# State-space stage and first mixture of experts: first half of the mixture begun early, and eight B products made by TensorE

## The diff under test

In steps 17, 19, ... 31 the B product no longer comes from VectorE. B (token by state) and dt*x (token by channel) of the second half are made in transposed form once, at steps 13 and 15. For each converted step ScalarE scales the identity by a column of B into four 128x128 diagonals, and TensorE multiplies the transposed dt*x by them into the PSUM banks that held the decays; the decays of these steps go to SBUF instead. The B row of these steps is no longer spread. Behind step 31 VectorE takes the statistics of the first half and normalises it between the gating of the two channel groups; TensorE transposes it ahead of the last projection and makes five first products behind it, into banks 0 to 4; ScalarE loads the square-root function ahead and copies the transposed half. The mixture's block then handles only the second half's normalising, whose transposed copy is made by VectorE, and the logits come right behind it.

```diff
+def layer_norm_divided(nc, dve, step, t, piece, x, xc, stats, s_deviation, s_normed):
+
+    dve.wait_ge(s_deviation, piece + 1)
+    step(nc.vector.reciprocal(stats[:, t, 2], stats[:, t, 2]))
+    for k in range(t.start, t.stop):
+        i = nc.vector.tensor_scalar(xc[:, k, :], x[:, k, :], stats[:, k, 0:1], stats[:, k, 2:3], ALU.subtract, ALU.mult)
+    i.then_inc(s_normed, 1)
...
+    bT = sb("bT", [P, CT, N_STATE])
+    dtxT = sb("dtxT", [P, HALVES, CT, P])
+    diag = sb("diag", [P, 2, CT, P])
+    decays = sb("decays", [P, HALVES, CH])
...
+    MADE = list(range(SECOND + 1, STEPS, 2))
+    SCALED = [g for g in range(STEPS) if g not in MADE]
+    scaled_before = lambda g: sum(b < g for b in SCALED)
...
                 if g == AHEAD:
                     act.wait_ge(s_gate_raw, NCH * HALVES)
                 elif g:
-                    before = g - 2 if g == AHEAD + 1 else g - 1
+                    before = g - 2 if g in MADE or g == AHEAD + 1 else g - 1
                     act.wait_ge(s_h, before * HALVES + e + 1)
                 act.wait_ge(s_dt, n * HALVES + e + 1)
-                nc.scalar.activation(decay_bank(g, e), dt[:, n, e, :], ACT.Exp, scale=neg_a[:, e, it:it + 1]).then_inc(s_abar, 1)
+                nc.scalar.activation(decays[:, e, :] if g in MADE else decay_bank(g, e), dt[:, n, e, :], ACT.Exp, scale=neg_a[:, e, it:it + 1]).then_inc(s_abar, 1)
+
+        def diagonals(g):
+
+            k, it = MADE.index(g), g % N_STATE
+            act.wait_ge(s_bT_sb, 1)
+            if k >= 2:
+                act.wait_ge(s_made, (k - 1) * HALVES)
+            for b in range(CT):
+                nc.scalar.activation(diag[:, k % 2, b, :], c["ident"][:, :], ACT.Copy, scale=bT[:, b, it:it + 1]).then_inc(s_diag_b, 1)
...
+            if g + 2 in MADE:
+                diagonals(g + 2)
...
+            elif g == 13:
+                act.wait_ge(s_bT, 1)
+                nc.scalar.activation(bT[:, :, :].rearrange("p b n -> p (b n)"), free_bank[0][:, 0:CT * N_STATE], ACT.Copy).then_inc(s_bT_sb, 1)
+            elif g == 15:
+                for e in range(HALVES):
+                    act.wait_ge(s_dtxT, e + 1)
+                    nc.scalar.activation(dtxT[:, e, :, :].rearrange("p b q -> p (b q)"), free_bank[e], ACT.Copy).then_inc(s_dtxT_sb, 1)
...
+        nc.scalar.activation(unused[:, 0:1], unused[:, 1:2], ACT.Sqrt)
+        begin.scalar(act)
...
-            dve.wait_ge(s_brow, g + 1)
+            dve.wait_ge(s_brow, scaled_before(g) + 1)
...
-                dve.wait_ge(s_dbx, g + 1)
+                if g in MADE:
+                    dve.wait_ge(s_made, MADE.index(g) * HALVES + e + 1)
+                else:
+                    dve.wait_ge(s_dbx, scaled_before(g) + 1)
                 if n:
 
                     dve.wait_ge(s_hc, (g - N_STATE) * HALVES + e + 1)
                 start = carry[:, it, e:e + 1] if n else 0.0
-                nc.vector.tensor_tensor_scan(h[:, g % BUFS, e, :], decay_bank(g, e), dbx[:, g % 2, e, :], start, ALU.mult, ALU.add).then_inc(s_h, 1)
-
-        def gated(n):
-
-            for e in range(HALVES):
-                dve.wait_ge(s_red, ((n + 1) * N_STATE - 1) * HALVES + e + 1)
-                dve.wait_ge(s_gate, n * HALVES + e + 1)
-                nc.vector.tensor_tensor(yg[:, n, e, :], gate[:, n, e, :], y_bank[e], ALU.mult).then_inc(s_yg, 1)
+                by, of = (decays[:, e, :], abar_bank[e]) if g in MADE else (decay_bank(g, e), dbx[:, g % 2, e, :])
+                nc.vector.tensor_tensor_scan(h[:, g % BUFS, e, :], by, of, start, ALU.mult, ALU.add).then_inc(s_h, 1)
+
+        def gated(n, e):
+
+            dve.wait_ge(s_red, ((n + 1) * N_STATE - 1) * HALVES + e + 1)
+            dve.wait_ge(s_gate, n * HALVES + e + 1)
+            nc.vector.tensor_tensor(yg[:, n, e, :], gate[:, n, e, :], y_bank[e], ALU.mult).then_inc(s_yg, 1)
...
-            scaled_input(g)
+            if g not in MADE:
+                scaled_input(g)
...
-        gated(1)
+        dve.wait_ge(s_added, 1)
+        begin.statistics(dve)
+        gated(1, 0)
+        begin.normalised(dve)
+        gated(1, 1)
         add_output(1)
...
+        def turned_b(n):
+
+            pe.wait_ge(s_dt, HALVES * (n + 1))
+            for b in range(CT):
+                for e in range(HALVES):
+                    i = nc.tensor.matmul(free_bank[0][:, b * N_STATE:(b + 1) * N_STATE], xs[:, n, e, b * P:(b + 1) * P], rbcT[:, e, R_DT:R_DT + N_STATE],
+                                         start=e == 0, stop=e == HALVES - 1)
+            i.then_inc(s_bT, 1)
+
+        def turned_dtx(n):
+
+            pe.wait_ge(s_dtx, n + 1)
+            pe.wait_ge(s_bT_sb, 1)
+            for e in range(HALVES):
+                for b in range(CT):
+                    i = nc.tensor.transpose(free_bank[e][:, b * P:(b + 1) * P], dtx[:, n, e, b * P:(b + 1) * P], ident[:, :])
+                i.then_inc(s_dtxT, 1)
+
+        def scaled_by_diagonals(g):
+
+            k = MADE.index(g)
+            pe.wait_ge(s_dtxT_sb, HALVES)
+            pe.wait_ge(s_diag_b, CT * (k + 1))
+            for e in range(HALVES):
+                pe.wait_ge(s_h, (g - 1) * HALVES + e + 1)
+                for b in range(CT):
+                    i = nc.tensor.matmul(abar_bank[e][:, b * P:(b + 1) * P], dtxT[:, e, b, :], diag[:, k % 2, b, :], start=True, stop=True)
+                i.then_inc(s_made, 1)
...
+            if g + 1 in SCALED:
+                b_row(g + 1)
             if g + 1 < STEPS:
-                b_row(g + 1)
                 c_row(g + 1)
...
+            if g + 1 in MADE:
+                scaled_by_diagonals(g + 1)
...
+            elif g == 13:
+                turned_b(1)
+            elif g == 15:
+                turned_dtx(1)
...
+        pe.wait_ge(s_added, 1)
+        begin.transposes(pe)
         project(1, range(CT))
+        pe.wait_ge(s_h, STEPS * HALVES)
+        pe.wait_ge(s_crow_sb, STEPS)
+        begin.products(pe)
...
+BEGUN = 5
...
-    for n in range(1, chunks):
-        order += [("first", 0), ("xT", n), ("first", 1), ("first", 2)]
+    if chunks > 1:
+        order += [("first", i) for i in range(BEGUN)] + [("xT", 1)]
     order.append(("logits", 0))
...
+    def bank_of(i):
+
+        return bank[i][:, 0:chunk] if begin and i < BEGUN else h_bank[i % H_BANKS]
+
+    def user_before(i):
+
+        return (i % H_BANKS if i < BEGUN + H_BANKS else i - H_BANKS) if begin else i - H_BANKS
+
+    def transposes(pe, n):
+
+        pe.wait_ge(s_xn, n + 1)
+        for t in range(CT):
+            i = nc.tensor.transpose(xT_bank[n][:, t * P:(t + 1) * P], xn[:, n * CT + t, :], c["ident"][:, :])
+        i.then_inc(s_xT, 1)
+
+    def first(pe, i):
+
+        n, u = divmod(i, UNITS)
+        pe.wait_ge(s_xT_sb, n + 1)
+        if i >= (BEGUN if begin else H_BANKS):
+            pe.wait_ge(s_a, user_before(i) + 1)
+        nc.tensor.matmul(bank_of(i), w["w1"][:, u, :], xT[:, n * chunk:(n + 1) * chunk], start=True, stop=True).then_inc(s_h, 1)
+
+    def copy_turned(act, n):
+
+        act.wait_ge(s_xT, n + 1)
+        nc.scalar.activation(xT[:, n * chunk:(n + 1) * chunk], xT_bank[n], ACT.Copy).then_inc(s_xT_sb, 1)
+
+    if begin:
+        first_step = []
+
+        def begin_statistics(dve):
+
+            first_step.append(Steps(dve, s_step))
+            layer_norm_statistics(nc, dve, first_step[0], tiles_of(0, chunks, tiles), x, raw, stats, s_variance)
+
+        def begin_normalised(dve):
+
+            layer_norm_divided(nc, dve, first_step[0], tiles_of(0, chunks, tiles), 0, x, xn, stats, s_deviation, s_xn)
+
+        def begin_scalar(act):
+
+            act.wait_ge(s_w, loaded)
+            layer_norm_on_scalar(nc, act, 0, chunks, tiles, stats, s_variance, s_deviation)
+            copy_turned(act, 0)
+
+        def begin_products(pe):
+
+            pe.wait_ge(s_w, loaded)
+            for i in range(BEGUN):
+                first(pe, i)
+
+        begin.statistics, begin.normalised, begin.scalar = begin_statistics, begin_normalised, begin_scalar
+        begin.transposes, begin.products = lambda pe: transposes(pe, 0), begin_products
+        yield
+    hidden = sb("hidden", [P, UNITS, tokens])
+    weighted = sb("weighted", [P, 2, D])
...
-        layer_norm_on_vector(nc, dve, step, chunks, tiles, x, xn, raw, stats, s_variance, s_deviation, s_xn)
+        if begin:
+            step.n = first_step[0].n
+            t = tiles_of(1, chunks, tiles)
+            layer_norm_statistics(nc, dve, step, t, x, raw, stats, s_variance)
+            layer_norm_divided(nc, dve, step, t, 1, x, xn, stats, s_deviation, s_xn)
+            dve.wait_ge(s_xT, 2)
+            nc.vector.tensor_copy(xT[:, chunk:], xT_bank[1]).then_inc(s_xT_sb, 1)
+        else:
+            layer_norm_on_vector(nc, dve, step, chunks, tiles, x, xn, raw, stats, s_variance, s_deviation, s_xn)
...
-        for kind, i in ORDER:
+        for kind, i in ORDER[1 + BEGUN if begin else 0:]:
...
+        with ExitStack() as both:
+            begin = Begin()
```

(60 more changed lines are left out.)

## The computation

```python
# layer 1: state space, 16 states, 256 channels, tokens scanned in order
xn = resid * rsqrt(mean(resid * resid) + EPS) * norm_w
skip = einsum('bld,ed->ble', xn, skip_w)
x = silu(conv(einsum('bld,ed->ble', xn, in_w)))
delta = softplus(einsum('ble,re->blr', x, wd1) @ wd2.T + wd2_b)
Bt = einsum('ble,ne->bln', x, wb)
Ct = einsum('ble,ne->bln', x, wc)
def step(h, inp):
    dt, b_t, c_t, x_t = inp
    A_bar = exp(dt[:, :, None] * A)
    h = A_bar * h + (dt * x_t)[:, :, None] * b_t[:, None, :]
    return h, einsum('ben,bn->be', h, c_t)
y = (y + x * W_D) * silu(skip)
x = x + einsum('ble,de->bld', y, out_w)
# layer 2: mixture, 8 experts, one chosen per token
xf = layernorm(x)
gates = softmax(xf @ Wg + bg);  idx = argmax(gates)
h = gelu(einsum('th,ehi->tei', xf, W1) + b1)
y = einsum('tei,eih->teh', h, W2) + b2
x = x + take_along_axis(y, idx[:, None, None], axis=1)[:, 0, :]
# layer 3: attention; layer 4: mixture with two experts chosen
```

## The kernel as it stood

| what | value |
|---|---|
| time, median of 3 | 423.89 us (422.54 to 424.12) |
| time of the profiled execution | 426.16 us |
| span of its slowest core (7) | 424.2 us |
| spans of the 8 cores | 412.2 to 424.2 us |
| busy TensorE / VectorE / ScalarE / GpSimd | 78% / 68% / 55% / 34% |

### Its profile

One profiled execution on the slowest core, in us unless ns is written; L12 is line 12 of the kernel. 1 busy time (PEld: TensorE's weight loads), 2 busy tenths in 40 slices (PEclk: granted clock), 3 DMA queues, 4 the chain that ended last, 5 costly groups with the idle time before them and its releaser, 6 DMA issues. The chain is left out here.

```text
span 424.2 us, 7306 instructions; the slowest of 8 cores (412.2 to 424.2 us)
## 1 busy us (share of the span) xinstructions
PE 329.2 (78%) x1782; PEld 151.9 (36%) x1782; DVE 288.4 (68%) x614; ACT 234.1 (55%) x458; POOL 143.5 (34%) x243
## 2 busy tenths in 40 slices
PE   2989967776776675599929888897777888979396
PEld 1433323232333232257814322232222223338376
DVE  2468998999999995323676987568887687300234
ACT  4364685365454450456325788356665898770280
POOL 2604786568898673401360411201000000100000
PEclk9998998889899999699967875575776688887779
DMA  5600000000000000000000669100000000000000
GB/s 130 110 0 1 2 0 1 1 2 1 0 0 3 5 0 0 2 2 0 2 10 25 199 174 225 35 2 2 0 2 1 2 2 2 2 2 2 0 0 14
DMA packets 14839, 10.18 MB, mean 24 GB/s; under 512 B 6088, under 2 KB 11873, under 8 KB 14800
## 3 DMA queue, kind: packets, MB, share of 16 engines
q1 hardware_dynamic: 14108, 9.58, 9.2%
q10 hardware_dynamic: 692, 0.14, 0.2%
HBM read 7.11 MB, written 2.59 MB: 23 GB/s over the span
## 5 line engine op out<-in xcount | busy, mean ns | idle before, releaser
L304 POOL TENSOR_TENSOR ssm_h<-ssm_h,ssm_c_rows 128x512 f32<-128x512 f32 x64 | 80.5, 1269 | 16.8 <-DVE ssm_h L518 12.1
L1395 ACT ACTIVATE att_before<-att_before,att_minus_maxima 128x512 f32<-128x512 f32 (+5 forms) x96 | 63.2, 660 | 16.7 <-DVE att_minus_maxima L1504 16.4
L648 PE MATMUL ps<-ssm_h,ident 128*128 128x512 f32 x128 | 65.0, 634 | 0.9 <-POOL ssm_h L304 0.8
L1504 DVE CUSTOM_DVE_ANT_0 att_before<-ps,later 128x512 f32<-128x512 f32 (+5 forms) x96 | 55.5, 618 | 12.3 <-PE ps L1638 7.1
L374 ACT ACTIVATE ps<-ssm_dt,ssm_neg_a 128x512 f32<-128x512 f32 x64 | 43.5, 691 | 8.9 <-DVE ssm_h L518 8.6
L629 PE MATMUL ps<-ssm_bc_parts,row_of 128*128 128x512 bf16 x64 | 20.5, 400 | 32.7 <-DVE ssm_dbx L504 30.2
L380 ACT ACTIVATE ssm_c_rows<-ps 128x512 f32<-128x512 f32 x32 | 19.1, 597 | 47.1 <-PE ps L629 44.3
L1528 DVE TENSOR_REDUCE att_top<-ps 128x2 f32<-128x1024 f32 (+1 forms) x32 | 36.8, 1154 | 11.0 <-PE ps L1687 5.9
L518 DVE TENSOR_TENSOR_SCAN ssm_h<-ps,ssm_carry,ssm_dbx 128x512 f32<-128x512 f32 x32 | 39.3, 1271 | 2.8 <-DVE ssm_dbx L504 2.8
L518 DVE TENSOR_TENSOR_SCAN ssm_h<-ps,ssm_dbx 128x512 f32<-128x512 f32 x32 | 37.5, 1211 | 3.0 <-ACT ps L374 1.6
L504 DVE TENSOR_TENSOR ssm_dbx<-ssm_dtx,ps 128x1024 f32<-128x1024 f32 x32 | 38.4, 1201 | 1.4 <-PE ps L629 1.3
(11 more groups left out here) (281 smaller groups left out, 508.0 us busy)
## 6 DMA issues: line engine op xcount, KB each, us to landing
stack_rows<-parts_then_experts SPq DMA_DIRECT2D x12, 192.0 KB
q_stack<-stack_rows SPq DMA_DIRECT2D x6, 200.0 KB
k_stack<-stack_rows SPq DMA_DIRECT2D x6, 200.0 KB
parts_then_experts<-in_L_ffn_W SPq DMA_DIRECT2D x2, 512.0 KB
parts_then_experts<-in_L_ffn_w SPq DMA_DIRECT2D x1, 1024.0 KB
x_sb<-in_L_attn_resid SPq DMA_DIRECT2D x2, 256.0 KB, 4.6
ssm_w_in_w<-in_L_attn_in_w ACTq DMA_DIRECT2D x1, 128.0 KB
ssm_w_skip_w<-in_L_attn_skip_w SPq DMA_DIRECT2D x1, 128.0 KB, 3.4
```

Of the source, the lines that this page charges most:

```text
L304: nc.gpsimd.tensor_tensor(v, v, c_rows[:, g % BUFS, :], ALU.mult).then_inc(s_hc, 1)
L648: nc.tensor.matmul(y_bank[e], ident[:, :], h[:, g % BUFS, e, :], start=g == SECOND, stop=g % N_STATE == N_STATE - 1).then_inc(s_red, 1)
L1395: e = nc.scalar.activation(v, v, ACT.Exp, bias=minus[:, m, j:j + 1], scale=-1.0, accum_out=sums[:, m, j:j + 1])
L1504: e = nc.vector.tensor_tensor_reduce(before[:, m % P_BUFS, j, 0:n], head_scores(i, j), c["later"][:, L - n:], -1.0, MINUS_OVER, ALU.add, A ...
```

## Measured

New time over old: 0.9886, so faster.

The changed kernel takes 418.77 us (median; 417.6 to 423.72) against 423.89 us: a ratio of 0.9886, with a 95% interval from 0.9848 to 0.9925, or 4.8 us less by that ratio (the two medians lie 5.1 us apart). The ratio leaves out the two highest runs, 423.63 and 423.72 us, in which TensorE of cores 2 and 3 was granted a mean clock of 0.84 to 0.85 against 0.89 to 0.90 on the other cores. The forecast number was 418.4 us. Both terms of the sum behind it were wrong, in opposite directions.

The account below looks back on a forecast made before the run. VectorE set the pace before; TensorE was to become the limit in the scans. Gains of 1 us there and 5 behind them make 6, less 0.5 for waits between engines: 418.4 us, range 413.5 to 424.0.

Parts of the forecast that it names:

- Both terms of the sum: Scans end about 1 us earlier; first output product comes 5 us sooner behind them; together 6 us.
- VectorE sets the pace, and a product and its gap are worth 1.37 us: Late state-space steps: VectorE begins one every 3.74 us; eight lost B products alone would be worth 11 us.
- TensorE becomes the limit, and the scans gain only about 1 us: Late step pairs: TensorE needs 6.8 us, four pairs 7.8, against VectorE's 6.2; scans end about 1 us earlier.
- The first converted step waits for the transposed copies: First late step with its B product on TensorE: it also waits for the transposed copies; no size given.
- The last addition comes 3 us later behind the scans: Behind the scans: queue of sums, transposes and normalising put the last addition about 3 us later than before.
- The first output product 21 us behind the scans: From last scan to first output product: 21 us instead of 26.0, 5 us gained, as early mixture work fills waits.
- TensorE falls to the lower clock in the scans, the way to 427 us: Slower case: TensorE at half clock for a third of fifteen late steps loses 9 us; chance of slower 0.12.

Follow-up runs that it names:

- filled_wait: The whole change plus five unused 128x512 f32 TensorE products at the head of the mixture's block, ahead of the second half's transposes: 417.12 us, ratio 0.9846.

## Review

### Why the number was right and the reasons were not

The forecast number, 418.4 us against a measured 418.77, was right by luck: its two terms missed by 5.5 and 6.7 us in opposite directions. The kernel became 4.8 us faster because eight B products of 1.20 us left VectorE's queue, which sets the pace of the late steps. With these products moved and nothing else, the kernel took 417.95 us, a ratio of 0.986, and steps 16 to 31 went from 60.39 to 53.90 us. With the mixture's early half and nothing else it took 424.7 us, a ratio of 1.005.

**VectorE sets the pace, and a product and its gap are worth 1.37 us: right.** A pair of late steps with no other work on TensorE fell from 7.49 to 6.48 us, where 7.49 - 1.37 leaves 6.12; most of the rest is a wait of 0.28 us ahead of the scan that takes the TensorE product. That product goes into the bank that the scan before it has just read, so it can't start earlier.

**TensorE becomes the limit, and the scans gain only about 1 us: wrong, the mis-sized term.** They gained 6.5. TensorE did become the limit, but in four of the eight pairs only and at a lower figure. The forecast added up busy times of records, 1.88 us for two sums and 1.05 for eight records of 128 columns, and came to 6.8 us of TensorE in a pair and 7.8 with a projection or direct term. Such times overlap in a full queue. From start to start the two sums of a step (identity products that add up the states) hold it 1.71 us, sixteen records of 128 columns 1.78 and a row of B or C that is spread over the partitions 0.22, which makes 2 x 1.71 + 3 x 0.22 + 1.78 = 5.9 us, under the 6.48 that the plain pair took. A direct term adds 0.86, which makes 6.7, and such pairs took 6.72 and 6.75; with a projection it was 7.04 and 6.75. These four pairs alone are 3.9 us of the 5.5 by which the term missed. A further product of 512 columns in each pair confirmed it: these four grew by 0.83 to 0.87 us, two plain pairs by 0.25 and by nothing. The kernel before could have told this: its two sums at 113.84, busy for 1.88 us, are followed by the projection's first product at 115.56, 1.72 us later:

```profile
113.84 1.88 PE L648 MATMUL ps<-ssm_h,ident 128*128 128x512 f32 x4
115.56 1.05 PE L655 MATMUL ps<-ssm_skip_outT,ssm_gate 128*128 128x128 f32 x8
```

**The first converted step waits for the transposed copies: right.** Its scan waited 0.92 us for TensorE's product.

**The last addition comes 3 us later behind the scans: right in kind, too large.** It came 2.05 us later (8.64 against 6.59). With the TensorE products alone it came 1.0 us later, by the longer queue of sums; with the early half alone 0.7, by the normalising between the two gatings.

**The first output product 21 us behind the scans: wrong, two costs left out.** It came at 27.68, later than the 26.00 of before.

- The barrier. The five first products stood ahead of the end of the state-space block on TensorE, so the mixture's block began behind them: VectorE began the second half's statistics 3.75 us after the addition instead of 0.33. With the five products moved into the mixture's block the wait was 0.33 again, the stretch 23.61 us and the kernel took 413.57. The forecast had carried the old 0.33 over.
- The clock. The logits took 3.55 us instead of 1.85 and three first products 4.95, at a granted clock of 0.50. With both of TensorE's waits in front filled by unused products, the 5.6 us ahead of the transposes and the 0.94 ahead of the logits, the clock stayed at 1.00 on all eight cores of one run, the logits took 1.92 us and the three first products 3.4, and the stretch 24.26 us: 3.4 us less. With only the long wait filled it took 27.02.

Taking both off leaves 27.68 - 3.4 - 3.4 = 20.9 us, the forecast's 21. That is arithmetic; no kernel with both changes was run. If it holds, the early half would have gained the forecast's 5 us, and all of that gain went into a barrier and a clock.

The square-root table was loaded ahead of time, off the path (1.28 us at 155.67), and for the first half this worked: its square roots took 0.21 us with no load ahead of them. In the mixture's block ScalarE loaded a table for the second half's square roots, on the path (VectorE's reciprocals waited 1.68 us for ScalarE), as the kernel before does there, too, in 1.28 us at 169.95:

```profile
172.70 1.28 ACT L94 ACT_TABLE_LOAD   x1 [7.91 <-DVE top_stats L69]
173.99 0.21 ACT L94 ACTIVATE top_stats<-top_stats 128x4 f32<-128x4 f32 x1
174.22 1.28 ACT L990 ACT_TABLE_LOAD   x1
```

This load of 1.28 us stands at the first function that ScalarE executes in the new block, with nothing but a copy (0.60 us at 164.20) since the first half's square roots. Why the table is loaded again is not shown; no run here moved the load.

**TensorE falls to the lower clock in the scans, the way to 427 us: did not happen.** The granted clock in steps 16 to 31 was 1.00 on all eight cores, higher than the 0.97 of these steps before. That mean of 0.97 holds one fall to half the clock, and it shows what such a fall costs: on core 7 the granted clock was 0.65, 0.50, 0.50 and 0.64 in the four microseconds from 110 to 114, and the two sums of that step, from 109.84 on, took 3.15 us instead of 1.88, which is 1.27 more where the prediction put 1.88. That such a fall comes when TensorE has no slack, and for a third of the late steps, was the author's estimate; no run shows it.

What stays open is what brings the clock down. Neither 5.6 us of rest alone nor sixteen narrow logits records alone explain it: with the long rest filled, or with the five products moved so that no rest was longer than 1.6 us, it still fell, and with both rests filled the same narrow records ran at a granted clock of 1.00, in 1.92 us.

### What to carry to other kernels

Size a queue on TensorE from the start of one record to the start of the next where it is full, not by adding busy times: here two sums hold it 1.71 us and are busy for 1.88. Work that is pulled ahead of a block's end can hold up the engines that enter the next block, as it did VectorE and GpSimd here (VectorE began 3.75 us after the addition instead of 0.33, GpSimd at 170.67, when TensorE was through at 170.39), so put it behind the barrier unless they wait anyway; here that is worth 3.4 us. And when a forecast comes out right, check its terms in the two traces: here +5.5 and -6.7 us of error nearly cancelled.

### What the runs showed of the hardware that was not expected

- A rest of 0.94 us between four transposes and sixteen narrow products decided the clock of the next 6 us: with it unfilled the granted clock fell to 0.50 within the logits although TensorE had worked 4.5 of the 5.1 us ahead of the transposes (filled_wait), and with one product of 512 columns in it the clock stayed at 1.00. It was worth 27.02 - 24.26 = 2.8 us. The run with the rest filled is a single one; its eight cores agree.
- On core 0, a TensorE that was busier in the scans (51.0 of 53.9 us against 43.0 of 60.4) was granted a higher clock there, 1.00 against 0.97.
